# Attention scores of a cross-attention and mixture-of-experts kernel: each head's matmul contracts over its own 32 rows, as a row tile of the array

**Trace summary.** The page is one execution under the profiler, slowest core; times in us unless marked ns, Lnnn a source line. Parts: engine busy times, 40 slices in busy tenths (PEclk is TensorE's granted clock), DMA queues, the critical chain, the costliest instruction groups (busy, mean ns, idle before and its releaser), DMA issues.

```text
span 258.7 us, 5468 instructions
## 1 busy us (share of the span) xinstructions
PE 220.8 (85%) x1375; PEld 167.4 (65%) x1376; DVE 155.8 (60%) x579; ACT 128.0 (49%) x224; POOL 120.1 (46%) x150
## 2 busy tenths in 40 slices
PE   7997789986898899776999998999999999999400
PEld 6774444552764466433798987889878888898300
DVE  4985937558776857582479777445544455455135
ACT  1552387967356556853445444445445454554000
POOL 7849750695005635752636277743232333333400
PEclk9999999999689999996899999999999999999855
DMA  5910084330200010101221124321111111111068
GB/s 154 369 51 5 5 253 150 120 136 1 82 11 21 31 44 31 44 12 39 66 45 51 43 67 110 104 62 51 37 43 40 34 44 47 41 32 32 9 232 255
DMA packets 19835, 19.41 MB, mean 75 GB/s; under 512 B 2866, under 2 KB 16503, under 8 KB 19814
## 3 DMA queue, kind: packets, MB, share of 16 engines
q1 hardware_dynamic: 16704, 14.66, 19.1%
q0 software_dynamic: 2272, 4.24, 4.9%
q10 hardware_dynamic: 838, 0.25, 0.4%
HBM read 12.60 MB, written 6.73 MB: 75 GB/s over the span
## 4 chain that ended last, share of the span: by engine, by line
PE 60%; DVE 11%; DMA 9%; issue 6%; POOL 6%; ACT 4%; SPq 3%; POOLq 0%; DVEq 0%; ACTq 0%
PE work L597 12%; PE st L575 7%; PE st L576 6%; PE st L577 6%; PE opv L585 6%; PE opv L673 4%; DMA xb<-xg 4%; POOL xg L481 3%; PE st L663 3%; PE work L547 2%; PE work L648 2%; ACT ex L819 2%; PE work L580 2%; DMA split<-nmT 2%; DVE xs L867 2%
## 5 line engine op out<-in xcount | busy, mean ns | idle before, releaser
L491 POOL DMA_INDIRECT yr<-xb,ridx x39 | 38.1, 976 | 62.8 <-DVE xb L891 61.0
L481 POOL DMA_INDIRECT xg<-xs,row x32 | 32.0, 1001 | 36.0 <-DVE xs L1033 22.3
L741 ACT ACTIVATE qt<-st 128x512 f32<-128x512 f32 x39 | 23.4, 599 | 42.2 <-PE st L577 41.1
L597 PE MATMUL work<-wd_s,xnT 128*128 x312 | 41.4, 276 | 1.0 <-DVE xb L891 1.0
L597 PEld LDWEIGHTS work<-wd_s,xnT 128*128 128x128 f32 x312 | 37.9, 192 | 1.4 <-issue 1.4
L819 ACT ACTIVATE ex<-st 77x1024 f32<-77x1024 f32 x32 | 31.6, 1019 | 11.4 <-PE st L663 9.8
L879 DVE TENSOR_TENSOR qs_odd<-work,qs_odd 128x128 fp32r<-128x128 f32 x39 | 11.3, 291 | 42.2 <-ACT qs_odd L745 42.0
L966 DVE TENSOR_REDUCE nmx<-work 128x4 f32<-128x308 f32 x64 | 27.4, 473 | 13.6 <-PE work L648 13.4
L575 PE MATMUL st<-split,qs_odd 128*128 x78 | 34.7, 445 | 0.4 <-DVE qs_odd L879 0.3
L576 PE MATMUL st<-split,qs_odd 128*128 x78 | 31.3, 401 | 0.0
L577 PE MATMUL st<-split,qs_odd 128*128 x78 | 31.2, 400 | 0.0
(11 more groups left out here) (168 smaller groups left out, 372.2 us busy)
## 6 DMA issues: line engine op xcount, KB each, us to landing
wgu_s<-wgu_dram SPq DMA_DIRECT2D x8, 512.0 KB, 5.2
xb<-xg SPq DMA_DIRECT2D x39, 65.0 KB, 1.8
wd_s<-wd_dram SPq DMA_DIRECT2D x8, 256.0 KB, 4.4
xs<-yr SPq DMA_DIRECT2D x4, 512.0 KB, 5.1
xb<-x_dram SPq DMA_DIRECT2D x4, 256.0 KB, 5.5
yr<-xb,ridx POOLq DMA_INDIRECT x39, 2.2
xg<-padrow SPq DMA_DIRECT2D x8, 65.0 KB
xg<-xs,row POOLq DMA_INDIRECT x32, 2.4
```

The costliest lines, as they stand in the source:

```text
L481: pool.indirect_dma_start(out=xg, out_offset=bass.IndirectOffsetOnAxis(ap=row[:, t, k:k + 1], axis=0), in_=xs[:, t, k, :], in_offset=None) ...
L491: pool.indirect_dma_start(out=yr, out_offset=bass.IndirectOffsetOnAxis(ap=ridx[:, slot:slot + 1], axis=0), in_=ysb[:, slot, :], in_offset= ...
L597: last = nc.tensor.matmul(work[1][:, 0:D], hT[:, c % 2, P * n:P * n + P], wd_s[:, bass.ds(down_e, 1), D * n:D * n + D].rearrange("p a n -> ...
```

**Old kernel.**

- median of 3 runs: 258.77 us (257.41 to 259.2)
- the profiled execution's own time: 260.51 us
- its span in the profile: 258.7 us
- TensorE matmul busy: 220.8 us (85%)
- TensorE weight load busy: 167.4 us
- VectorE busy: 155.8 us
- ScalarE busy: 128.0 us
- GpSimd busy: 120.1 us
- exp at L819: 32 of 1,019 ns
- granted TensorE clock, mean: 0.946 of full speed

**Computes.**

```
def xattn(x, y, Wq, bq, Wkv, bkv, Wo, bo):
    q = (einsum('bld,ed->ble', x, Wq) + bq).reshape(b, l, 16, 8)
    kv = (einsum('bmc,ec->bme', y, Wkv) + bkv).reshape(b, m, 16, 16)
    k, v = kv[..., :8], kv[..., 8:]
    att = softmax(einsum('blhd,bmhd->blmh', q, k) / sqrt(8), axis=2)
    out = einsum('blmh,bmhd->blhd', att, v).reshape(b, l, d)
    return einsum('bld,ed->ble', out, Wo) + bo

def ffn(x, gate_w, wg, wu, wd):            # per token: the top 2 of 8 experts
    top_v, top_i = top_k(x @ gate_w.T, 2)
    probs = softmax(top_v)
    acc = sum over the chosen experts e of
          prob[e] * ((silu(x @ wg[e].T) * (x @ wu[e].T)) @ wd[e].T)

x = x + xattn(layernorm(x), ctx, ...)
x = x + ffn(layernorm(x), ...)
```

**Modification.** Each of the two matmuls of a step S takes only the 32 rows of its own head from the keys and from the queries, rows 32g to 32g+31, in place of all 128 rows. The two heads of a step use neighbouring strips (0 and 1, or 2 and 3), and their results still go to two different PSUM banks. The zero rows of the keys stay where they are, since step R reads them. Nothing else is changed.

```diff
                     for g in range(2 * (n % 2), 2 * (n % 2) + 2):
-                        last = nc.tensor.matmul(st[0:M, g, :], keys(b)[:, i, g, :], qs[b % 2][:, i, :], start=True, stop=True)
+                        r = slice(32 * g, 32 * g + 32)
+                        last = nc.tensor.matmul(st[0:M, g, :], keys(b)[r, i, g, :], qs[b % 2][r, i, :], start=True, stop=True)
                     last.then_inc(s_s, 1)
```

**Effect.** Slower: a run takes 1.9% more time than it did.

| | before | after |
|---|---|---|
| median | 258.79 us (257.41 to 259.2, 4 runs) | 266.75 us (263.0, 263.82, 269.68, 271.81) |
| ratio, with 95% interval | 1 | 1.0189 (1.0145 to 1.0233) |
| mean granted clock | 0.946 in the profiled execution | 0.916, 0.921, 0.885, 0.889, in the order of the times above |
| profiled execution, span | 258.7 us | 261.2 us |

The kernel became slower. The ratio leaves out the two longer runs, but here they belong to the picture, since their clock is lower too. By the median of all four the loss is 3.1%.

A forecast was written before the change was run, and what follows sets the result against it. A chain hopping between engines, TensorE most loaded, was taken as the bound. Queue gains of 1 us and perhaps 1 more, plus 1 us from earlier exps, about half reaching the end, saved 1.3 us: 257.5 us, range 254.5 to 261.0.

The forecast's parts named there:

- a lighter load and a lower clock: Rival on the slow side: lighter pairs let the clock fall as between 66 and 82 us; slower by over 1%, chance 0.23.
- the wrong mechanism: Slow side at the score pairs: serial pairs with two switches cost 6.4 us, about two thirds seen, 263.0 us; chance 0.23.
- Two strips stream together: At each of 32 score pairs, different 32-row strips and PSUM banks remove one of two streams; full gain 7.4 us.
- a change of tiling costs about 0.10 us on each side: Around each row-tiled score pair the array switches tiling twice, about 0.10 us each, judged from the column-tiled attend-times-value matmuls.
- the pair at 0.43 us with the switch: A row-tiled score pair holds TensorE's queue 0.10 + 0.40 - 0.07 = 0.43 us against 0.46; 1 us over 32 pairs.
- The mis-sized term: Length of two score strips streaming together, taken as the 0.40 us of one matmul alone.
- The gain on the chain: Queue 1 us, perhaps 1 more beside column-tiled groups, exp starts another 1 us; about half reaches the end, 1.3 us saved.

**Why the prediction was wrong.**

The prediction was 257.5 us, within 254.5 to 261.0, with a small gain as the likeliest; measured were 266.75 us against 258.79 (median of four runs each), ratio 1.0189 (1.0145 to 1.0233) with the two longer runs left out.

**The main cause of the loss is the clock.** With two strips of 32 rows per pair, TensorE is granted its lower clock, 1.2 GHz, in more stretches. The same changed kernel was profiled twice: where the clock held, the stretch of the first eight pairs took 10.85 us, where it fell to half for 6.5 us of it, 13.42 us. In the trace with the falls, an execution of 263.00 us, the changed kernel was 3.27 us behind the old one at the first expert tile, all of it gathered before 69 us, where it has two half-speed stretches that the old one has not. Over its eight runs the mean clock was 0.885 to 0.932 and the time 259.6 to 271.8 us, against about 0.946 and 259 us before. The runs of 265 us and more left no trace; that they are longer for the same reason rests on their clocks, 0.885 to 0.926.

**How few rows are in use matters for the clock, beside how long TensorE is busy.** With strips of 64 rows in place of 32, and the same number of matmuls and of changes of tiling, the clock was 0.927 to 0.951 and the time 260.3 us, a ratio of 1.0042 (1.001 to 1.0074). By the medians, the clock went from 0.947 in the kernel before to 0.9355 with 64 rows and 0.916 with 32, so about two thirds of the fall come with the step from 64 to 32 rows. This comparison carries the argument. The two kernels were not run side by side; the second set of the changed kernel ran on another chip, and the old kernel's clock was alike on those two chips (0.947 and 0.946). On the chip of the 64-row strips, the kernel with its 32-row pair issued twice, and so with more time busy, fell to 0.921 and 0.896 in two of four runs, where the 64-row strips never fell under 0.927 in ten. With one full matmul of 512 columns added to each row-tiled pair, which is more work, the clock was 0.939 to 0.957 and the time 261.44 us, below the changed kernel's median; this agrees, but it adds busy time too. With one matmul per pair, full height gave 258.44 us at a median clock of 0.9325, and 32 rows gave 263.5 us at 0.9165, but half of those last runs, 259.94 to 261.91 us, are near the old kernel's time, so it is weak support. The Trainium skill, "TensorE: Matmul & The Clock Gate", section "What's actually happening", has the clock follow how busy TensorE has been. The runs agree in part: with a full matmul left out of 30 pairs the clock went from 0.947 to 0.9325. But a rule of busy time alone would treat strips of 32 and 64 rows alike, and the measured clocks, 0.885 to 0.932 against 0.927 to 0.951, speak against that here. Whether the chip senses rows, switching activity or something that goes with them was not tried.

**The step that failed.** The prediction named a lighter load and a lower clock as one way to the slow side, but left it out of its sum and gave slower by over 1% a chance of 0.23. It also priced that side by the wrong mechanism: 6.4 us for pairs that would run one after the other, of which two thirds would be seen. They ran together, 0.46 us for two against 0.63, and where they lost, the traces show the clock: with the clock held, nothing was lost up to 65 us. The kernel before already held a warning, a stretch from 66 to 82 us at a clock of 0.79 with TensorE busy 15.3 of 16 us and no row tile in it. It issues transposes of the identity there that only fill time, and the clock was low all the same, which suggests that it had little margin; that was not tested. The high busy share is in part the slow clock itself, and just before this fall TensorE had waited 2.27 us for VectorE.

**Two strips stream together, and a change of tiling costs about 0.10 us on each side.** Both were predicted, and both were measured so. The same three row-max matmuls hold the queue for 0.43 us with no change of tiling beside them (34.43 - 34.00, before), 0.53 us with one (38.67 - 38.14, before, behind the column tiles), and 0.62 us with two (38.43 - 37.81 and 34.29 - 33.67 in the changed kernel at full clock). The Trainium skill, "TensorEngine Tiling (Array Packing)", section "Key Properties", says that a change of mode drains TensorE; these numbers agree. Three row-max matmuls behind column tiles and then a pair hold the queue 39.13 - 38.14 = 0.99 us before and 38.81 - 37.81 = 1.00 us after: the pair itself gives back 0.46 - 0.38 = 0.08 us, and the matmuls ahead of it take 0.09 us more. The prediction had the pair at 0.43 us with the switch; it measured 0.38 + 0.09 = 0.47. The mis-sized term is the length of two strips together, 0.46 us and not the 0.40 of one old matmul.

**The gain on the chain was small, as said, but it came from other places.** Where the clock held, eight pairs gained 11.20 - 10.85 = 0.35 us, but 14 pairs no more than 31.78 - 31.47 = 0.31 us. That is 0.02 us a pair; for 32 pairs it would make 0.7 us, an estimate, where the prediction had 1.3. Nor was the gain even. Where two pairs stand side by side, four matmuls share their two changes of tiling, and they hold the queue 0.90 us in place of 1.35; at single pairs the queue gained nothing or lost. And where the next pair waits for an exp, it starts sooner (0.69 us from one pair to the next in place of 0.96), since a pair is ready after 0.46 us in place of 0.63. So the size of this term is in part luck. Even the execution in which the clock held up to 65 us lost its gain in later half-speed stretches, and took 259.6 us, the old kernel's median.

**There was little to gain, and a clock to lose.** With one full matmul left out of 30 of the 32 pairs, and no change of tiling, the kernel took 258.44 us against 259.11, a ratio of 0.9993 (0.9961 to 1.0025), with a somewhat lower clock. Its three runs at clocks of 0.945 to 0.951 took 257.66 to 258.39 us, so TensorE's queue was a poor measure of what there is to win.

**What stays open.** The clock varies from run to run in one and the same kernel (0.897 to 0.932 in four runs on one chip), and what decides on which side a run falls was not found. Nor does the mean clock alone fix the time: one run took 265.07 us at 0.926 and another 262.89 us at 0.916. With the row-tiled pair issued twice, about as much busy time as with the full matmul but in strips of 32 rows, the kernel ran from 258.93 to 269.79 us at clocks of 0.896 to 0.940. Two of these four runs are like those with the full matmul and two are not, so whether added work must be of full height to hold the clock is not shown. The changed kernel and the one with 64-row strips were not run side by side.

**What to carry to other kernels.**

Before making matmuls smaller in a kernel whose clock already has half-speed stretches, look at the granted clock window by window, and treat the rows in use as something that may hold it up: here 64-row strips with the same overlap cost 0.4%, 32-row strips 1.9% and 1.7% in two sets of runs. A row tile that gets its pair done in 0.46 us in place of 0.63 gains little between full-array matmuls, because each change of tiling costs about 0.1 us on either side; pairs that stand next to each other share it. And leave out a piece of work entirely first: when that hardly moves the time, at the same clock, there is little in making it faster.

**What was not expected of the hardware.**

- More work can be faster: one added 128-row matmul of 512 columns in each of 32 row-tiled pairs went with a median clock of 0.940 in place of 0.921 and 0.9025 in the two sets of the changed kernel, and with a median of 261.44 us in place of 263.98 and 266.75, though single runs of the changed kernel were as short as 259.6 us.
- One program can spread widely, and its clock with it: with one 32-row matmul per pair ten runs lay between 259.94 us (clock 0.938) and 277.29 us (clock 0.837), while the kernel before stayed within 257.54 and 260.61 us beside it, at 0.945 to 0.959.
- A half-speed stretch cost nothing where TensorE was not on the chain. The one at 108 us of the changed kernel, 6 us long with TensorE busy throughout, left the distance to the old kernel as it was (3.37 us at 106 us, 3.27 us at 122 us), since GpSimd's transfers set the pace there.
